# GpSimd drains ahead of its wait for the result of each of the first seven experts

## The chip, the cores and the metric

The kernel runs on one core of one Trainium2 chip. The metric is the device time of one execution in microseconds (us). A profile is one further execution, recorded by the hardware profiler.

## The reference, cut to what matters

A two-layer graph network (2,500 nodes of 256 features, 40,000 edges of 8 types) is added to `x`, and then a feed-forward layer of 8 experts, of which each node uses one.

```
x = x + gnn(layernorm(x))                 # two relational layers: gather by src, sum by dst, 8 matrices
h = layernorm(x)
idx = argmax(softmax(h @ gate_w + gate_b))  # the expert of each node, its probability prb, its place pos in the expert's buffer
kept = pos < C                            # C = ceil(1.25 * 2500 / 8) = 391
buf[idx, pos] = h
hmid = relu(buf[e] @ w1[e] + b1[e]);  ybuf[e] = hmid @ w2[e] + b2[e]
x = x + nan_to_num(ybuf[idx, pos] * prb * kept)
```

## The kernel before, in words

Each engine has its own written-out program; semaphores tie them together, and there is no scheduler. The graph part takes the first four fifths of the time. GpSimd (POOL) issues one indirect transfer for each chunk of 128 edges, `gather` at line 483, 308 of them for each of the two layers; TensorE sums the gathered rows, VectorE adds the sums. In the second layer the nodes are also routed: POOL scatters the 20 blocks of node rows into the experts' slots in DRAM by indirect transfers (line 518).

Then come the 8 experts, two to an iteration. For expert `e` TensorE multiplies 392 slots by `w1` and `w2`, each product split in three to keep float32 accuracy (lines 935 to 937), and turns the result back (line 959); ScalarE scales it (line 736). VectorE's `result` (lines 1322 to 1340) replaces infinities and adds the residual; its last instruction, at line 1339, increments `y_result`. VectorE runs `result` for an expert behind the splits for the next one, so the result of one expert comes while TensorE is at the next. For the last expert `result` runs in two halves of two slot tiles.

POOL's `send` writes the rows of an expert back to their nodes in `out`. It waits for `y_result` (line 528 before the change), raises a count named `claimed`, and issues four indirect transfers (line 530), which raise `y_sent` as they land. The first six experts are sent in a loop of three iterations with two experts each, the seventh stands behind the loop, and the eighth is sent in two parts of two transfers (`part` is 0 or 1; for all others it is `None`). After that POOL waits for both `y_sent` (line 541), and the program closes: every engine drains, and a barrier lets them go (all at line 130). Who waits for POOL in this part: VectorE, before it writes a `y_out` buffer anew (line 1332), and SyncE, before it loads a `slot_info` buffer anew (lines 429 to 431), both on `y_sent` of two experts earlier.

POOL also drains at its start, at lines 445, 456, 473 and 475, between its own small set-up instructions. In this kernel `pool.drain()` is an instruction of its own in POOL's program; what follows it on POOL starts once it has ended.

Of the kernel before, what the change touches and what calls it, by code (L numbers as in the profile page):

```python
# [128 lines left out]
def build(nc, io, out):  # L129
    with ExitStack() as ctx:  # L130
# [312 lines left out]
        def _(pool):  # L443
# [80 lines left out]
            def send(half, v, part=None):  # L524

                e = half * 2 + v
                pool.wait_ge(y_result, e + 1 + (part or 0))
                pool.sem_inc(L[1]["claimed"], 1)
                for j in range(SLOT_TILES) if part is None else range(2 * part, 2 * part + 2):
                    pool.indirect_dma_start(  # L530
                        out, bass.IndirectOffsetOnAxis(ap=slot_info[v][:, j, 0:1], axis=0), y_out[v][:, j, :], None,
                        bounds_check=N - 1, oob_is_err=False).then_inc(y_sent[v], 16)

            with pool.Fori(0, EXPERTS // 2 - 1) as half:
                for v in range(2):
                    send(half, v)
            send(EXPERTS // 2 - 1, 0)
            for part in range(2):
                send(EXPERTS // 2 - 1, 1, part)
# [865 lines left out]
```

## Time and profile before

| | us |
|---|---|
| median of 3 runs | 1052.8 |
| the three runs | 1052.80, 1054.91, 1051.23 |
| the profiled execution's own time | 1051.07 |
| its span, first to last instruction | 1049.3 |
| mean granted TensorE clock, share of full speed | 0.937 |

The span is what the trace shows; the execution's own time is 1.8 us longer. Times inside the trace count from the span's start. Engines are PE (TensorE), PEld (its weight loads), DVE (VectorE), ACT (ScalarE), POOL (GpSimd) and SP (SyncE); a name with a q behind it is the engine's sequencer, where waits, drains, branches and register moves run, which are not counted as busy. Of an indirect transfer POOL's row shows how long POOL is at it; the data lands later.

### The profile page before, as it was taken

The page shows a single profiled execution, that of the slowest core. Times are in us where ns is not written, and L with a number is a line of the kernel's source. Part 1 is how long each engine was busy: PE and PEld are TensorE (multiplying, and loading weights), DVE is VectorE, ACT ScalarE, POOL GpSimd, SP SyncE. Part 2 cuts the span into 40 slices and gives each one's busy share as a digit, 9 for nine tenths or more (in the row PEclk, how much of TensorE's full clock was granted, in tenths as well). Part 3 has the DMA queues.
Part 4 walks back from the last instruction along what each step waited for, and adds up shares of the span by engine and source line. Part 5 has one row for each costly group of instructions (what it writes and reads, how often), then busy time and mean ns, then how long its engine had stood idle before and what let it go on. Part 6 is the DMA issues. An engine that isn't in the chain of part 4 may idle for free.

```text
span 1049.3 us, 20350 instructions
## 1 busy us (share of the span) xinstructions
PE 893.8 (85%) x5192; PEld 770.5 (73%) x5192; DVE 587.7 (56%) x1733; ACT 219.6 (21%) x321; POOL 652.2 (62%) x695
## 2 busy tenths in 40 slices
PE   1597997998897999788899997989999946999992
PEld 1476786887776877676786786878777745999992
DVE  6744454454543644244475665455656423789994
ACT  4001111111111212101111121012112013566561
POOL 3677777777777777277777777777777720031223
PEclk9989899898998999869899999999999966999996
DMA  8334635435436444133434435434444412645630
GB/s 263 119 108 119 188 113 154 153 112 144 117 113 223 119 115 145 37 107 113 143 109 118 144 113 148 113 113 112 117 114 116 155 40 76 199 138 167 187 93 19
DMA packets 73909, 133.66 MB, mean 127 GB/s; under 512 B 18280, under 2 KB 49034, under 8 KB 73785
## 3 DMA queue, kind: packets, MB, share of 16 engines
q0 software_dynamic: 32784, 85.78, 28.5%
q1 hardware_dynamic: 35022, 40.89, 12.5%
q10 hardware_dynamic: 5979, 5.60, 1.6%
q8 instruction: 46, 0.75, 0.3%
q14 instruction: 78, 0.64, 0.2%
HBM read 113.09 MB, written 22.48 MB: 129 GB/s over the span
## 4 chain that ended last, share of the span: by engine, by line
PE 47%; POOL 21%; DMA 15%; issue 13%; DVE 3%; DVEq 1%; ACT 0%; SPq 0%; POOLq 0%; ACTq 0%
POOL ring L483 20%; PE bank L780 14%; DMA ring<-table,src_rows 13%; PE bank L810 12%; PE bank L935 5%; PE bank L936 4%; PE bank L937 4%; PE bank L798 2%; PE bank L800 2%; DMA rows<-in_x 1%; DVE accum L1142 1%; PE bank L829 1%; PE bank L959 1%; PE bank L944 1%; PE bank L821 1%
## 5 line engine op out<-in xcount | busy, mean ns | idle before, releaser
L483 POOL DMA_INDIRECT ring<-table,src_rows x616 | 586.6, 952 | 215.3 <-issue 197.9
L780 PEld LDWEIGHTS bank<-hot,ring 128*128 128x128 f32 x2464 | 365.2, 203 | 168.1 <-DMA ring<-table,src_rows 124.9
L780 PE MATMUL bank<-hot,ring 128*128 128x112 f32 x2464 | 406.7, 294 | 82.2 <-DMA ring<-table,src_rows 68.0
L1142 DVE TENSOR_TENSOR accum<-bank,accum 128x224 f32 x626 | 245.1, 392 | 367.0 <-PE bank L780 334.8
L810 PE MATMUL bank<-weights,accum 128*128 128x256 f32 x1280 | 378.3, 394 | 0.1
L810 PEld LDWEIGHTS bank<-weights,accum 128*128 128x128 f32 x1280 | 209.6, 197 | 7.4 <-DVE accum L1142 0.3
L1138 DVE TENSOR_SCALAR hot<-key_iota,key 128x112 f32<-128x112 f32 x626 | 181.8, 293 | 0.1
L530 POOL DMA_INDIRECT out<-y_out,slot_info x32 | 36.0, 1125 | 136.7 <-DVE y_out L1339 129.7
L606 ACT ACTIVATE accum<-empty_rows 128x2048 f32<-128x2048 f32 x37 | 70.8, 1914 | 188.4 <-PE bank L810 180.1
L588 ACT ACTIVATE turned_rows<-bank 128x256 f32<-128x256 f32 x40 | 15.4, 384 | 221.3 <-PE bank L789 204.5
L593 ACT ACTIVATE rows<-bank 128x256 f32<-128x256 f32 x20 | 7.7, 385 | 246.6 <-PE bank L810 246.6
L935 PE MATMUL bank<-slot_hi,w_hi 128*128 128x392 f32 x128 | 44.8, 350 | 1.2 <-DVE slot_lo L1345 1.2
L798 PE MATMUL bank<-weights,turned_rows 128*128 128x256 f32 x160 | 43.7, 398 | 1.1 <-DVE rows L1155 1.1
L936 PE MATMUL bank<-slot_lo,w_hi 128*128 128x392 f32 x128 | 44.5, 348 | 0.0
L935 PE MATMUL bank<-mid_hi,w_hi 128*128 128x392 f32 x128 | 44.4, 347 | 0.0
L937 PE MATMUL bank<-slot_hi,w_lo 128*128 128x392 f32 x128 | 44.4, 347 | 0.0
L936 PE MATMUL bank<-mid_lo,w_hi 128*128 128x392 f32 x128 | 43.6, 341 | 0.0
L937 PE MATMUL bank<-mid_hi,w_lo 128*128 128x392 f32 x128 | 43.5, 340 | 0.0
L709 ACT ACTIVATE mid_full<-bank,bias_cols 128x392 f32<-128x392 f32 x64 | 37.7, 589 | 23.0 <-PE bank L937 23.0
L798 PEld LDWEIGHTS bank<-weights,turned_rows 128*128 128x128 f32 x160 | 31.8, 201 | 6.0 <-issue 1.5
L518 POOL DMA_INDIRECT dispatched<-rows,slot_to x20 | 19.9, 997 | 22.8 <-DVEq L1228 17.0
L1355 DVE TENSOR_TENSOR mid_lo<-mid_full,mid_hi 128x784 fp32r<-128x784 f32 x32 | 31.2, 976 | 2.4
(162 smaller groups left out, 627.6 us busy)
## 6 DMA issues: line engine op xcount, KB each, us to landing
single<-table SPq DMA_DIRECT2D x1280, 1.0 KB
w_raw<-in_L_ffn_w SPq DMA_DIRECT2D x16, 1024.0 KB, 6.2
ring<-table,src_rows POOLq DMA_INDIRECT x616, 2.8
dispatched<-empty_rows SPq DMA_DIRECT2D x16, 393.5 KB
weights<-in_L_gnn_W SPq DMA_DIRECT2D x4, 1024.0 KB, 7.5
slot_rows<-dispatched SPq DMA_DIRECT2D x8, 392.0 KB
slot_res<-dispatched SPq DMA_DIRECT2D x8, 392.0 KB
table<-rows ACTq DMA_DIRECT2D x19, 128.0 KB
```

The source lines that it names most:

```text
L483: pool.indirect_dma_start(ring[:, q, :], None, table[l], bass.IndirectOffsetOnAxis(ap=src_rows[:, c:c + 1], axis=0),).then_inc(L[l]["slot" ...
L530: pool.indirect_dma_start(out, bass.IndirectOffsetOnAxis(ap=slot_info[v][:, j, 0:1], axis=0), y_out[v][:, j, :], None, bounds_check=N - 1, ...
L606: nc.scalar.activation(accum[:, :, :, held(b)].rearrange("c h r n -> c (h r) n"), zeros[:, None, 0:P].to_broadcast([128, H * R, P]), ACT.C ...
L709: nc.scalar.activation(mid_full[:, t, :], bank[t % 2][:, 0:SLOTS], ACT.Relu, bias=bias_cols[:, bass.ds(e * FT + t, 1)]).then_inc(mid_out, 1)
L780: last = nc.tensor.matmul(chunk_sum[c % SUMS][:, h, :], rows_in[:, h * 128:(h + 1) * 128], hot[:, c % HOTS, :], start=True, stop=True)
L798: nc.tensor.matmul(block_sum[b % 2], turned_rows[:, b % 2, h, :], weights[l][:, h, R, :], start=(h == 0), stop=False)
L810: ins = nc.tensor.matmul(block_sum[b % 2], accum[:, h, r, held(b)], weights[l][:, h, r, :], start=False, stop=(w == W_STEPS - 1))
L935: nc.tensor.matmul(to, hi, x_hi, start=first, stop=False)
L936: nc.tensor.matmul(to, hi, x_lo, start=False, stop=False)
L937: return nc.tensor.matmul(to, lo, x_hi, start=False, stop=last)
L1138: V.tensor_scalar(hot[:, u % HOTS, :], key_iota[:, :], key[:, bass.ds(column, 1)], None, ALU.is_equal).then_inc(S["hot"], 1)
L1142: return V.tensor_tensor(at, chunk_sum[u % SUMS].rearrange("c h (r n) -> c h r n", r=R), at, ALU.add)
```

## The change

A drain is put ahead of the wait in `send`, where all four transfers of an expert go out at once. So it runs once for each of experts 0 to 6 (two drains in the loop's body, one behind the loop) and not for the two parts of expert 7. Nothing else changes, but for a register setting at the loop's head that now stands behind the first drain.

```diff
             def send(half, v, part=None):
 
                 e = half * 2 + v
+                if part is None:
+                    pool.drain()
                 pool.wait_ge(y_result, e + 1 + (part or 0))
                 pool.sem_inc(L[1]["claimed"], 1)
                 for j in range(SLOT_TILES) if part is None else range(2 * part, 2 * part + 2):
```

## Rows read from the trace of the kernel before

**Rows 1.** The page: the span, busy time, and the chain that ended last
```profile
span 1049.3 us, 20350 instructions
PE 893.8 (85%) x5192; PEld 770.5 (73%) x5192; DVE 587.7 (56%) x1733; ACT 219.6 (21%) x321; POOL 652.2 (62%) x695
```

**Rows 2.** Windows at the end: busy us (and instructions) of each engine
```profile
core 0: us, PE busy (x) PEld busy (x) DVE busy (x) ACT busy (x) POOL busy (x), PEclk, DMA share, GB/s
1029.00:1036.00 7.00, 1.08 (x8) 0.83 (x8) 4.88 (x10) 1.72 (x5) 4.59 (x5) 0.77 0.06 15
1036.00:1042.30 6.30, 0.00 (x0) 0.00 (x0) 1.51 (x3) 0.00 (x0) 3.31 (x4) 0.50 0.21 64
1042.30:1049.30 7.00, 0.00 (x0) 0.00 (x0) 0.00 (x0) 0.00 (x0) 0.00 (x0) 0.50 0.00 0
```

**Rows 3.** Line 130, the close: ns min/median/max, first and last start us
```profile
L130 POOLq EVENT_SEMAPHORE  x2: 17/17/17, 1049.1 to 1049.2; - x2
...
L130 ACTq DRAIN  x1: 1221/1221/1221, 1030.3 to 1030.3; - x1
L130 DVEq DRAIN  x1: 700/700/700, 1037.0 to 1037.0; - x1
L130 POOLq COMPARE_BRANCH  x1: 38/38/38, 1042.5 to 1042.5; - x1
L130 POOLq DRAIN  x1: 6450/6450/6450, 1042.6 to 1042.6; - x1
```

**Rows 4.** Timeline of POOL, 1013 us to the end: start, length, idle before
```profile
1017.35 1.31 POOL L530 DMA_INDIRECT out<-y_out,slot_info  x1 [0.31 <-issue]
1028.84 0.96 POOL L530 DMA_INDIRECT out<-y_out,slot_info  x1 [10.19 <-DVE y_out L1339]
...
1032.79 0.96 POOL L530 DMA_INDIRECT out<-y_out,slot_info  x1 [0.30 <-issue]
1035.24 0.97 POOL L530 DMA_INDIRECT out<-y_out,slot_info  x1 [1.50 <-DVE y_out L1339]
1036.52 1.18 POOL L530 DMA_INDIRECT out<-y_out,slot_info  x1 [0.30 <-issue]
1038.59 0.96 POOL L530 DMA_INDIRECT out<-y_out,slot_info  x1 [0.89 <-DVE y_out L1339]
1039.86 0.96 POOL L530 DMA_INDIRECT out<-y_out,slot_info  x1 [0.30 <-issue]
```

**Rows 5.** Timeline of POOL, the start: two set-up instructions and the first gather
```profile
0.82 0.52 POOL L444 MEMSET rows<- 64x514 f32 x1 [0.29 <-POOLq L1401]
...
6.78 0.10 POOL L474 MEMSET weights<- 1x7 f32 x1
...
31.74 1.20 POOL L483 DMA_INDIRECT ring<-table,src_rows  x1 [8.30 <-issue]
```

**Rows 6.** Lines 445, 475 and 494 on POOL's sequencer: drains and first waits
```profile
L445 POOLq DRAIN  x1: 581/581/581, 0.8 to 0.8; - x1
...
L475 POOLq DRAIN  x1: 158/158/158, 6.8 to 6.8; - x1
...
L494 POOLq EVENT_SEMAPHORE  x2: 11006/20751/30496, 19.8 to 406.5; - x2
```

**Rows 7.** Lines 483, 518 and 530: all of POOL's indirect transfers
```profile
L483 POOL DMA_INDIRECT ring<-table,src_rows x616: 942/949/2135, 31.7 to 824.4; - x154
...
L518 POOL DMA_INDIRECT dispatched<-rows,slot_to x20: 983/987/1132, 825.7 to 867.0; - x20
...
L530 POOL DMA_INDIRECT out<-y_out,slot_info x32: 961/1160/1351, 919.6 to 1039.9; - x32
...
DMA to landing us min/median/max: 2.1/2.5/3.7
```

**Rows 8.** Waits of POOL: us in total, times, longest
```profile
POOL out L530 <- DVE y_out L1339: 129.7, 9, 51.5
```

**Rows 9.** Timeline of DVE: the end of the seventh expert's result
```profile
1026.69 1.22 DVE L1339 TENSOR_TENSOR y_out<-y_out,slot_res 98x1024 f32<-98x1024 f32 x1
```

## The prediction

> **What bounds the kernel now.** I read the page first: PE is busy for 85% of the span, POOL for 62% [rows 1]. The change touches POOL alone, and only where the experts' results are sent, so the question is where POOL stands on the path there. Next the waits: over all nine sends POOL sat idle for 129.7 us until VectorE's result came, 51.5 us of it before the first [rows 8]. While the experts run, POOL waits and nobody waits for it. Then the windows at the end: in the last 7.0 us no engine has a busy instruction and no DMA moves anything [rows 2]. What fills them stands in the rows of the closing line: POOL's sequencer is in one DRAIN for 6,450 ns, from 1042.6 us to 1049.05, and the barrier follows at 1049.1 [rows 3]. POOL's last transfer had left the engine at 1039.86 + 0.96 = 1040.82 us [rows 4], and the branch behind the wait for both `y_sent` had run at 1042.5 [rows 3], so all data sent had landed. ACT's and DVE's drains began at 1030.3 and 1037.0 and took 1.22 and 0.70 us [rows 3]; POOL's is what the end waits for. It is on the path with its whole length, 0.6% of the time.
>
> This is work of the drain itself, not a wait for an instruction. POOL's drains at the start took no such time: the one of line 445 began at 0.8 us and took 581 ns, as long as the memset before it ran (0.82 + 0.52 us), and the one of line 475 took 158 ns over a memset at 6.78 of 0.10 [rows 5, 6]. Those end within 0.1 us of the engine's work. What lies between them and the closing one is 616 + 20 + 32 = 668 indirect transfers [rows 7].
>
> **The change, part by part.** It adds seven drains, removes nothing and moves no transfer. The first comes behind the 20 scatters, the others each behind the four transfers of the expert before.
>
> Cost of the drains where they stand. Behind each on POOL are the wait for `y_result`, a few register moves and four transfers; VectorE and SyncE wait for `y_sent` of two experts back, which landed before the expert between was sent. The idle time that covers a drain is 51.5 us for the first [rows 8] and 10.19 us for the seventh [rows 4]; the five between share 129.7 - 51.5 - 10.19 - 1.50 - 0.89 = 65.6 us [rows 4, 8], 13 us each. The seventh is the tight one. The transfer before it starts at 1017.35 and ends at 1018.66 [rows 4]; landing takes 3.7 us at most from issue [rows 7], so it has landed by 1021.05. VectorE's result is there at 1026.69 + 1.22 = 1027.91 [rows 9]. Even a drain that first waits for the landing and then takes the full 6.45 us ends at 1027.50, before it would hold up the send. If that cover were gone, there is another: the seventh expert's last transfer ends at 1032.79 + 0.96 = 1033.75, the next begins at 1035.24, and transfers follow each other by 0.30 us at least [rows 4], which leaves 1.19 us. So I cost the seven drains at nothing on the path, with bounds of 0 and, for a drain of a microsecond more than the closing one, still 0 (0.6 us late against 1.19 us).
>
> What it does to the closing drain. The trace has one price for a drain behind transfers, 6.45 us [rows 3], and one without, under 0.1 us [rows 5, 6]. What the 6.45 us grow with is not in the trace. If they are an account of transfers issued since the last drain, the new closing drain has only those behind the seventh drain to settle: four of expert 7 and four of expert 8, so 8. With all 668 in the account now, 6.45 x 8 / 668 = 0.08 us remain and 6.37 us are saved. With only this stage's 32 in it, 6.45 x 8 / 32 = 1.61 us remain and 4.84 us are saved. If the price is fixed, nothing is saved: that is the lower bound, and the first rival. I take an account, because the transfers are the one thing that sets the two kinds of drain apart, and everything the drain could wait for is over when it begins [rows 2, 3]. Between 4.84 and 6.37 no row lies nearer to either, so I take the middle, 5.6 us.
>
> A rule that speaks against this is in the Trainium skill, Runtime: NRT & Kernel Launch, section The ~15µs preamble/postamble breakdown: profiles carry a trace epilogue of about 6.2 us that is the same for every kernel and is not in the execution time. If the 6.45 us were that, the sum would be 0. Here the execution's own time is longer than the span that holds the drain (1051.07 against 1049.3 us), so the trace does not bear that reading out.
>
> The sum: seven drains 0, closing drain -5.6. The profiled execution took 1051.07 us and would take 1045.5. It lies 1.7 us under the median of the runs, 1052.8; by that median I predict **1047.2 us**.
>
> **The rivals.**
>
> *The price is fixed: no change, 1052.8 us.* Any drain with a transfer behind it since the last costs 6.45 us, however many there were. The eight transfers behind the seventh drain are enough, the closing drain stays at 6.45, and the seven others vanish in the idle time. For it: one row of such a drain is all there is, and a check of a fixed number of queues would look the same. The case that a drain in mid-program does not settle what the closing one settles, so that the change does nothing, gives the same time. Against it: the drains of the start, though they have no transfers before them.
>
> *Each drain makes the next transfer late: slower, 1057.5 us.* If the 6.45 us are POOL changing over from its transfer code to something else, it must change back, and it can do so only when the next transfer comes, behind the wait. The first transfer of each expert would be 6.45 us late. For the first six experts the idle time takes it. The seventh would start at 1028.84 + 6.45 = 1035.29 and be through 6.45 us later, at 1040.20; the last four transfers need 0.97 + 1.18 + 0.96 + 0.96 and four gaps of 0.30, 5.27 us in all [rows 4], and would end at 1045.47 instead of 1040.82. That is +4.65 us, with the closing drain as it was. It decides from a delay of 1.19 us on. Against it: the first transfer of the program started 0.9 us behind the end of its wait (19.8 + 11.0 = 30.8, start 31.74) [rows 5, 6], and the seventh expert's first 0.93 us behind the result (1027.91, 1028.84) [rows 4, 9]: coming from set-up instructions cost no more than coming from transfers.
>
> The Trainium skill has a rule of this kind, GPSIMD Engine Reference, section Instruction dispatch: the first call to freshly loaded code pays some 6 us more, with no instruction in the profile. By that figure, as an estimate, the delay would be much the same as above; the 0.9 us behind the first wait of this trace do not show it for transfers.
>
> **How the numbers follow.** The account has 0.62, the fixed price 0.32, the late transfer 0.06. About 0.3%, 3.2 us, is what a measurement of this kernel can tell from no change; the account saves more than that at both of its ends. So faster 0.62, same 0.32, slower 0.06. The three runs lie from 1.6 us under to 2.1 us over their median. The forecast's own range is 1052.8 - 6.4 - 1.6 = 1044.8 to 1052.8 - 4.8 + 2.1 = 1050.1. Faster and same together must be in the range for 8 in 10, so it runs from 1044.8 to 1052.8 + 2.1 = 1054.9; the slower case is left out.
>
> **What would show it.** Right: POOL's closing DRAIN at line 130 well under 2 us, the barrier right behind the wait for `y_sent`, and seven new DRAIN rows on POOL's sequencer, the first (behind 636 transfers) the longest, all ended before the results; POOL's first transfer of the seventh expert still 0.9 us behind VectorE's line 1339. Fixed price: seven or eight drains of about 6.45 us each. Late transfers: the gap behind line 1339 grows by microseconds. The forecast is wrong if the closing drain stays above 3.2 us, or if something before 1042 us moves.

## The result, and the profile after

The changed kernel took 1045.13 us, the median of 6 runs (1043.41 to 1046.27), against 1052.26 us of before beside it (6 runs, 1049.16 to 1054.97): a ratio of 0.9929, with an interval of 0.9907 to 0.995. In a second measurement, of 12 runs, it was 0.9956 (0.9938 to 0.9974). It is faster in both, by 5.3 to 9.8 us in the first and 2.7 to 6.5 us in the second.

The page of the changed kernel gives the span, which was 1049.3 us [rows 1]:

```profile
span 1042.8 us, 20360 instructions
PE 895.8 (86%) x5192; PEld 772.6 (74%) x5192; DVE 587.4 (56%) x1733; ACT 219.4 (21%) x321; POOL 651.7 (62%) x695
```

The closing line 130 after the change (ns min/median/max, first and last start in us). The drain of 6,450 ns [rows 3] takes 702:

```profile
L130 POOLq EVENT_SEMAPHORE  x2: 17/17/17, 1042.7 to 1042.7; - x2
...
L130 POOLq COMPARE_BRANCH  x1: 38/38/38, 1041.8 to 1041.8; - x1
L130 POOLq DRAIN  x1: 702/702/702, 1041.9 to 1041.9; - x1
```

The windows at the end, with the same columns as in [rows 2]: the stretch in which nothing is busy shrank from 7.0 to 1.5 us.

```profile
1035.00:1041.30 6.30, 0.00 (x0) 0.00 (x0) 1.79 (x3) 0.00 (x0) 3.59 (x4) 0.50 0.21 64
1041.30:1042.84 1.54, 0.00 (x0) 0.00 (x0) 0.00 (x0) 0.00 (x0) 0.00 (x0) 0.50 0.00 0
```

The seven new drains, at line 528 now: all of them, then the first and the seventh alone.

```profile
L528 POOLq DRAIN  x7: 5249/5497/7163, 863.9 to 1014.1; - x7
...
L528 POOLq DRAIN  x1: 7163/7163/7163, 863.9 to 863.9; - x1
...
L528 POOLq DRAIN  x1: 5497/5497/5497, 1014.1 to 1014.1; - x1
```

A drain's row begins when the sequencer reaches it, while the transfers ahead of it are still on the engine, so a good part of these lengths is waiting: 3.32 of the first's 7.16 us, until the last scatter leaves the engine at 867.26. What counts is the end. The seventh ends at 1014.1 + 5.5 = 1019.6 us. POOL's timeline and VectorE's, of the same stretch (start, length, idle before):

```profile
866.13 1.13 POOL L518 DMA_INDIRECT dispatched<-rows,slot_to  x1 [0.30 <-issue]
...
1016.59 1.31 POOL L532 DMA_INDIRECT out<-y_out,slot_info  x1 [0.30 <-issue]
1028.45 0.96 POOL L532 DMA_INDIRECT out<-y_out,slot_info  x1 [10.56 <-issue]
...
1032.40 1.23 POOL L532 DMA_INDIRECT out<-y_out,slot_info  x1 [0.31 <-issue]
1034.52 0.96 POOL L532 DMA_INDIRECT out<-y_out,slot_info  x1 [0.89 <-DVE y_out L1341]
```

```profile
1025.94 1.23 DVE L1341 TENSOR_TENSOR y_out<-y_out,slot_res 98x1024 f32<-98x1024 f32 x1
```

The seventh expert's result is there at 1027.17, 7.5 us after the seventh drain. From that result to the end of the span it is 1042.84 - 1027.17 = 15.67 us; before it was 1049.29 - 1027.91 = 21.38 [rows 4, 9]. The difference, 5.71 us, is the closing drain's 6.45 - 0.70 = 5.75 but for 0.04. The other 0.74 us between the two spans lie ahead of the result, and the last scatter starts 0.87 us sooner (866.13 against 867.00). On POOL that scatter stands ahead of the first new drain, so the shift isn't the drains' doing. Executions of one kernel differ by more: in the profile of the second measurement the changed kernel's seventh result comes at 1030.45, and from there to the end it is 15.62 us again.

### The profile page after: what moved, and what is told of

It is laid out like the page before. It is cut to its first block, busy times and chain, and to the rows that moved or that the text cites. A ratio compares the mean times of both kernels' runs of the same rounds, so it can differ in the third digit from the quotient of the medians.

```text
span 1042.8 us, 20360 instructions
## 1 busy us (share of the span) xinstructions
PE 895.8 (86%) x5192; PEld 772.6 (74%) x5192; DVE 587.4 (56%) x1733; ACT 219.4 (21%) x321; POOL 651.7 (62%) x695
## 4 chain that ended last, share of the span: by engine, by line
PE 45%; POOL 21%; DMA 15%; issue 12%; DVE 4%; DVEq 1%; POOLq 0%; SPq 0%; ACT 0%
POOL ring L483 20%; PE bank L782 14%; DMA ring<-table,src_rows 13%; PE bank L812 12%; PE bank L937 4%; PE bank L938 4%; PE bank L939 4%; PE bank L800 2%; PE bank L802 1%; DMA rows<-in_x 1%; POOL out L532 1%; DVE accum L1144 1%; PE bank L831 1%; PE bank L946 1%; PE bank L823 1%
```

## The experiments

The theory: a drain settles an account that has one entry for each indirect transfer issued since the last drain. From the changed kernel alone, 0.70 us for 8 transfers gives about 0.08 us each, and then 6.45 us are some 80 transfers, neither 32 nor 668. So the theory needs a bound, and its rivals were still a price of the first drain alone, and a price by time.

### What a drain costs behind a known number of transfers

Here each drain stands behind a wait that sees all transfers landed, so that its row holds its own work alone. The diff is to the kernel before:

```diff
                     gather(l, c, n % RING)
+                    if n + 1 in ((), (24, 72, 168))[l] + (len(GATHERED),):
+                        pool.wait_ge(S["summed"], c + 1)
+                        pool.drain()
...
+            pool.wait_ge(disp_in, NK * 16)
+            pool.drain()
             with pool.Fori(0, EXPERTS // 2 - 1) as half:
```

> Drains behind waits that see every transfer landed, so that each drain's row is its own work: behind 308 transfers at the end of layer 1, behind 24, 48, 96 and 140 in layer 2, behind the 20 scatters, and at the close behind the 32 sends. Theory 1 (an account by count since the last drain, without limit): about 0.08 us for each transfer and 0.06 fixed, from 0.70 us for 8: 24.7, 2.0, 3.9, 7.7, 11.3, 1.7 and 2.6 us. Theory 2 (the same price for each, but no more than some 80 transfers are ever open, from 6.45 us in the kernel before): 6.45, 2.0, 3.9, 6.45, 6.45, 1.7, 2.6. Theory 3 (only the first drain behind transfers is dear, later ones are not): one near 6.45, all others at most 0.7, the closing one too. Theory 4 (older transfers are settled now and then while new ones are issued, in bulk): 24 and 48 as in theory 1, the long ones anywhere from 0 to 6.45. The kernel as a whole is slower by tens of us, since the waits stop the gathers of layer 2.

The drains of this run in order of time, behind 308, 24, 48, 96, 140, 20 and 32 transfers:

```profile
L501 POOLq DRAIN  x1: 2187/2187/2187, 422.3 to 422.3; - x1
...
L501 POOLq DRAIN  x1: 2023/2023/2023, 470.3 to 470.3; - x1
...
L501 POOLq DRAIN  x1: 3957/3957/3957, 536.8 to 536.8; - x1
...
L501 POOLq DRAIN  x1: 7877/7877/7877, 664.2 to 664.2; - x1
...
L501 POOLq DRAIN  x1: 3794/3794/3794, 857.6 to 857.6; - x1
...
L538 POOLq DRAIN  x1: 1689/1689/1689, 893.3 to 893.3; - x1
...
L130 POOLq DRAIN  x1: 2671/2671/2671, 1066.3 to 1066.3; - x1
```

20, 24, 32, 48 and 96 transfers lie on a line: (7.877 - 2.023) / (96 - 24) = 0.0813 us each. A line through ten closing or waited-for drains of this run and those below, behind 2 to 96 transfers (2, 8, 20, 24, 32 twice, 48, 64 twice, 96), has 0.0816 us for each and 0.056 fixed, and misses none by more than 0.017. A price of the first drain alone falls, and so does a bound near 80, since 96 cost 7.88. But 308 transfers cost what 26 should, and 140 what 46 should: 282 and 94 are missing, and 282 is 3 x 94. Something settles 94 at a time on the way, as theory 4 had it. (The run took 1071.01 us, since its waits stop the gathers. This run, the next and the three with 32 transfers more were timed once each, at 1071 to 1113 us; only the lengths of their drains are used.)

### Where the account is settled on the way

The same with drains at other places:

```diff
-                    if n + 1 in ((), (24, 72, 168))[l] + (len(GATHERED),):
+                    if n + 1 in ((105, 217), (116, 236))[l] + (len(GATHERED),):
```

> What bounds the account. Drains behind landed transfers after 105, 112 and 91 transfers in layer 1, after 116, 120 and 72 in layer 2, 20 scatters, 32 sends. Ten drains behind 2 to 96 transfers lie on 0.056 us + 0.0816 us each; those behind 308 and 140 read as 26 and 46, 3 x 94 and 94 fewer. If 94 are settled whenever some 114 are open: 8.6, 9.2 and 7.5 us, then 1.9 and 2.2 (22 and 26 left), 5.9, 1.7, 2.7. If the place is sooner, between 97 and 105: 0.95, 1.5, 7.5, 1.9, 2.2, 5.9. If settling on the way goes by place in the program and not by the count since the last drain, the values fit neither.

The drains behind 105, 112, 91, 116, 120 and 72 gathers:

```profile
L501 POOLq DRAIN  x1: 8639/8639/8639, 166.0 to 166.0; - x1
...
L501 POOLq DRAIN  x1: 9194/9194/9194, 319.2 to 319.2; - x1
...
L501 POOLq DRAIN  x1: 7469/7469/7469, 448.6 to 448.6; - x1
...
L501 POOLq DRAIN  x1: 1855/1855/1855, 612.6 to 612.6; - x1
...
L501 POOLq DRAIN  x1: 2161/2161/2161, 770.3 to 770.3; - x1
...
L501 POOLq DRAIN  x1: 5917/5917/5917, 872.1 to 872.1; - x1
```

All six are within 0.05 us of the first alternative. Up to 112 gathers stay open; of 116 only 22 do, so 94 were settled between the 113th and the 116th. This counts from the last drain: the places in the program differ from those of the run before. From this the kernel before can be booked, though no run measures its account between the gathers and the scatters: of 616 gathers 6 x 94 are settled and 52 open, 20 scatters and 32 sends make 104, and the closing drain's 6.45 us are (6.45 - 0.056) / 0.0816 = 78. By this booking 26 are missing, and they had gone by the end of the scatters: in the changed kernel the first drain ends at 863.94 + 7.16 = 871.10, 3.84 us behind the last scatter's end (866.13 + 1.13 = 867.26), which is 46 transfers and not 72. With the 32 sends these 46 make the 78 of the closing drain. Why 26 should go with the scatters, whose rows are twice as long, was not tried; 20 scatters with nothing open before them cost 1.69 us above, the price of 20.

The Trainium skill, DMA: Bandwidth & Descriptors, section SWDGE vs HWDGE vs iDMA, says that such transfers' descriptors are appended to rings in a part of SBUF set aside for them. A full ring would fit a bound of this kind; no run here shows the ring.

### By transfer or by rows, and with no drain at all

32 transfers more, of data that nobody reads, between the scatters and the first send; one after another (the lines that set up `spare` and `spare_in` are left out):

```diff
+            pool.drain()
+            for i in range(32):
+                pool.indirect_dma_start(
+                    spare[0:128, :], None, table[1],
+                    bass.IndirectOffsetOnAxis(ap=src_rows[0:128, i:i + 1], axis=0)).then_inc(spare_in, 16)
+                pool.wait_ge(spare_in, 16 * (i + 1))
             with pool.Fori(0, EXPERTS // 2 - 1) as half:
```

> One drain behind the scatters, then 32 transfers more of 128 rows whose data nobody reads, one after another, then the 32 sends without a drain: 64 transfers at the close. Theories 1 and 2: closing drain 64 x 0.08 + 0.06 = 5.2 us. Theory 3: at most 0.7. Theory 4: at most 5.2. If only time since the last drain counts, more than 6.45, since the close comes later.

The same with `0:16` in place of `0:128`, and the first version without its drain:

> As the run with 32 transfers more of 128 rows, but each of 16 rows. If the account is by transfer, the closing drain is the same as there, 5.2 us. If it is by rows, the 32 small ones count as 4 of 128 rows and it is 36 x 0.08 + 0.06 = 2.9 us.

> The 32 transfers more of 128 rows, and no drain ahead of the close: 700 transfers in all. Fixed price, or a limit that was already reached before: 6.45 us as in the kernel before. An account that was at some 80 open transfers and goes on: 112 x 0.08 + 0.06 = 9.0 us. All 668 in the account by equal shares: 6.45 x 700 / 668 = 6.76 us. Settled in bulk on the way: anything under 6.45.

The closing drain of each (128 rows, 16 rows, 128 rows without the drain):

```profile
L130 POOLq DRAIN  x1: 5293/5293/5293, 1103.4 to 1103.4; - x1
```

```profile
L130 POOLq DRAIN  x1: 5288/5288/5288, 1096.2 to 1096.2; - x1
```

```profile
L130 POOLq DRAIN  x1: 9063/9063/9063, 1102.0 to 1102.0; - x1
```

64 transfers cost 5.29 us whether half of them have 128 rows or 16: the account is by transfer. Without the drain the price rises by 9.06 - 6.45 = 2.61 us for the 32 more, 0.0816 each. A fixed price falls here for good, and equal shares over all transfers (6.76 us) with it.

### One drain of the seven

Each of these has a single drain, ahead of the loop or ahead of the seventh expert:

```diff
+            pool.drain()
             with pool.Fori(0, EXPERTS // 2 - 1) as half:
                 for v in range(2):
                     send(half, v)
             send(EXPERTS // 2 - 1, 0)
```

```diff
                     send(half, v)
+            pool.drain()
             send(EXPERTS // 2 - 1, 0)
```

> One drain, ahead of the first expert's wait alone; 32 transfers behind it at the close. An account by transfer: closing drain 2.6 us, the run 3.8 us faster than before. Only the last drain's nearness in time counts: closing drain as before, 6.45 us, no gain. Any one drain settles it for good: 0.7 us and a gain of 5.75.

> One drain, ahead of the seventh expert's wait alone; 8 transfers behind it at the close. An account by transfer: closing drain 0.70 us as in the changed kernel, gain 5.75 us as there; the one drain settles what the seven settled between them, 72 open transfers or so at 0.08 us, 5.8 us, and ends near 1024.5, ahead of the result at 1027.9. If the six other drains do part of the gain, it is smaller than that of the changed kernel run beside it.

The closing drain with the first drain alone, and then, with the seventh alone, that drain (line 537), the sends around it on POOL's timeline, and the close:

```profile
L130 POOLq DRAIN  x1: 2680/2680/2680, 1043.5 to 1043.5; - x1
```

```profile
L537 POOLq DRAIN  x1: 9565/9565/9565, 1013.9 to 1013.9; - x1
```

```profile
1016.38 1.30 POOL L530 DMA_INDIRECT out<-y_out,slot_info  x1 [0.30 <-issue]
1027.87 0.96 POOL L530 DMA_INDIRECT out<-y_out,slot_info  x1 [10.19 <-DVE y_out L1340]
```

```profile
L130 POOLq DRAIN  x1: 712/712/712, 1041.6 to 1041.6; - x1
```

The first drain alone leaves 32 transfers, 2.68 us, some 170 us after it: time since the drain doesn't count. The seventh alone does the whole work. It ends at 1013.93 + 9.57 = 1023.5, 5.8 us behind the last transfer's end (1016.38 + 1.30 = 1017.68), as 70 open transfers should (78 less the 8 that come later), and still ahead of the result; the closing drain is as in the changed kernel. The ratios to before were 0.9958 (0.994 to 0.9975) for the first alone, 0.9959 (0.994 to 0.9978) for the seventh alone, and 0.9956 (0.9938 to 0.9974) for the changed kernel beside them:

> The changed kernel again beside the others: closing drain 0.70 us, gain 5.75 us from the close alone; a gain above 6.5 us would say that something ahead of the close moved as well.

Its closing drain was 702 ns again. Timing can't separate 3.8 from 5.7 us here; the drains' rows do.

### A drain without cover

The changed kernel with the condition taken away, so that it also drains ahead of both parts of the eighth expert:

```diff
-                if part is None:
-                    pool.drain()
+                pool.drain()
```

> The changed kernel with a drain also ahead of each of the two parts of the eighth expert, where there is no idle time. A drain waits for the landing of the transfers before it: the first part begins some 0.8 us later, the second some 2 us later, the closing drain falls from 0.70 to about 0.25 us: 1.5 to 2 us slower than the changed kernel, still 4 us faster than before. If a drain does not wait for landings: under 0.5 us slower, or a little faster.

The two drains, the close, and the eighth expert's sends on POOL's timeline:

```profile
L527 POOLq DRAIN  x1: 5828/5828/5828, 1029.4 to 1029.4; - x1
...
L527 POOLq DRAIN  x1: 3599/3599/3599, 1036.5 to 1036.5; - x1
...
L130 POOLq DRAIN  x1: 207/207/207, 1045.1 to 1045.1; - x1
```

```profile
1031.90 1.23 POOL L531 DMA_INDIRECT out<-y_out,slot_info  x1 [0.30 <-issue]
1036.21 1.08 POOL L531 DMA_INDIRECT out<-y_out,slot_info  x1 [3.07 <-issue]
...
1041.09 0.96 POOL L531 DMA_INDIRECT out<-y_out,slot_info  x1 [2.53 <-issue]
```

The ratio to before is 0.9985 (0.9967 to 1.0004), which shows no gain any more, where the changed kernel beside it had 0.9956. The drain ahead of the first part ends at 1029.43 + 5.83 = 1035.26, 2.1 us behind the last send's end (1033.13). Settling four transfers accounts for 0.056 + 4 x 0.0816 = 0.38 us of that; the rest fits a wait for the landing, as 3.36 us from the last send's start lie within the 2.1 to 3.7 us that landing takes [rows 7]. The next transfer starts 0.95 us later still. POOL stands idle for 3.07 us where it was 0.89, and 2.53 us ahead of the second part where the changed kernel has 0.90. Together that is 3.8 us more of idle time for 0.50 us less at the close. From the seventh expert's result (1026.67) to the end it is 18.8 us, against 15.7 in the changed kernel and 21.4 before: 3.2 of the 5.7 us are lost. The expectation, 1.5 to 2 us, had the first part begin 0.8 us later; behind its own result it begins 2.2 us later (1036.21 - 1033.10 = 3.11 against 1034.52 - 1033.59 = 0.93).

### A drain behind the last send

```diff
+            pool.drain()
             for v in range(2):
                 pool.wait_ge(y_sent[v], EXPERTS // 2 * SLOT_TILES * 16)
```

> The changed kernel with one drain more, behind the last transfer and ahead of the final waits for landing, which stay. If a drain settles the older transfers while the last one is still on its way, it ends 0.4 us behind the last landing; the waits are then over at once, the closing drain has no transfer to settle and takes 0.06 us, and from VectorE's last result to the end it takes 0.3 to 0.5 us less than in the changed kernel. If a drain settles only after the last landing, 0.70 us move from the closing drain to this one and nothing is gained. Too little for the time: ratio to before as in the changed kernel, 0.993 to 0.996.

The new drain and the closing one:

```profile
L542 POOLq DRAIN  x1: 3766/3766/3766, 1038.9 to 1038.9; - x1
```

```profile
L130 POOLq DRAIN  x1: 53/53/53, 1042.9 to 1042.9; - x1
```

With nothing open a drain takes 0.053 us. VectorE's last result was there at 1036.91 + 0.69 = 1037.60 and the span ends at 1043.18, 5.58 us later; in the changed kernel it is 1036.25 + 0.69 = 1036.94 and 1042.84, 5.90 us. So 0.32 us are saved, as the first theory of the expectation has it (older transfers are settled while the last is on its way) and not the second, by which nothing is saved. The ratio to before was 0.9945 (0.9921 to 0.9968), which doesn't set it apart from the changed kernel.

## Why the prediction was right or wrong

- **The bound was read rightly.** The closing drain was on the path with its whole length: 5.75 us left its row, and 5.71 us left the stretch from the seventh result to the end. The measured 1045.13 us lies inside the range and 2 us under the forecast of 1047.2.
- **The step that failed is the size of the account**, the one term of the sum that isn't nothing. That the price is an account of transfers since the last drain was right. But "with all 668 in the account" and "with only this stage's 32 in it" were the two ends, 0.08 or 1.61 us to remain, and the middle of the two gave -5.6. Neither end was real. A transfer costs 0.0816 us, some 78 were open, 8 remain, and that makes 0.70 us and -5.75. The middle came within 0.15 us by chance: neither end knew how many transfers are settled on the way.
- **"The first (behind 636 transfers) the longest"** was wrong in the same way. Its row was the longest, 7.16 us, but its own work was 3.84 us, where the account of 668 would have given 6.45 x 636 / 668 = 6.14; with the seventh alone, a drain took 5.8 us of work behind some 70.
- **The seven drains cost nothing**, as predicted. The tight place had 7.5 us to spare and not 0.41, since a drain behind four transfers isn't the full 6.45 us: it ended 1.75 us behind the last one's end on POOL.
- **"Still 0.9 us behind VectorE's line 1339"** failed for the seventh expert: its first transfer started 1028.45 - 1027.17 = 1.28 us behind the result. With the seventh drain alone it was 0.94 (1026.93 to 1027.87). The 0.3 us were inside the 1.19 us of slack and cost nothing; the next part still waited for VectorE.
- **The rivals.** The seven new rows, 5.2 to 7.2 us long, look like the sign of the fixed price, but what they hold beyond their own work is waiting, and the closing drain took 0.70. The fixed price fell with the runs of 64 and of 700 transfers as well. The late transfers fell too: nothing grew by microseconds, and the rule of the Trainium skill in GPSIMD Engine Reference, section Instruction dispatch, about 6 us for freshly loaded code, is not seen behind any of the changed kernel's seven drains (0.94 to 1.28 us from the result to the transfer).
- **The rule on the trace epilogue** (Runtime: NRT & Kernel Launch, section The ~15µs preamble/postamble breakdown, of the Trainium skill) did not apply to this drain: 5.75 us left the profile, and the measured time fell by 7.1 and 4.6 us.
- **The rest** of the first measurement, 7.1 against 5.75 us, is inside its interval, and the second gave 0.44% or 4.6 us. No run shows that the change gains more than the closing drain. "If something before 1042 us moves" was a sign of being wrong, and the profile does stand 0.74 us sooner before the result; as that begins ahead of the first new drain, it says nothing against the account.

## What to carry to other kernels

Where GpSimd has issued indirect transfers, look at the length of its DRAIN in the closing rows: it grows with the transfers since the last drain, though all have long landed (here up to 112 gathers; beyond that, part of them is settled on the way). One drain in idle time, as late as an idle stretch of its length allows, takes it off the path. The six earlier ones took nothing more off the close; they only let the seventh end 7.5 us ahead of the result in place of 3.4. A drain also waits for what is on its way, so the two without idle time around them gave back 3.2 of the 5.7 us here.

## What was not expected of the hardware

- The price of a drain is by transfer, 0.0816 us and 0.056 fixed, the same for 16 and 128 rows and for gathers, scatters and sends; it is paid in the drain, not as the transfers land.
- Between 113 and 116 open gathers, 94 are settled without a drain. POOL's rows show no time for it: the 113th to the 116th behind a drain take 0.95 us each with 0.30 us before each, as those ahead of them, where by the drain's price 94 would take 7.7 us. How it is done stays open.
- Why the first transfer behind the seventh drain starts 0.3 us later when the loop holds drains too, and not when that drain is the only one, stays open.
